# A logits copy moved behind the next chunk's normalising, and two constants loaded at the start of the kernel

### Which function is being tuned?

```python
h = tok(x, ...)                              # image patches, two matmuls
h = concatenate([h, table[x_txt]], axis=1)   # 16 x 141 tokens of width 256
h = h + selective_scan_block(layernorm(h))
h = h + ternary_ffn(layernorm(h))
h = h + attention(layernorm(h))              # see below
h = h + moe(layernorm(h))                    # 8 experts, top 2, capacity limited

# attention: 16 heads of 16; softmax weights and Cauchy weights, averaged
S = einsum('bhnd,bhmd->bhnm', Q, K) / 4
W_tau = softmax(S)
W_sigma = 1 / ((1 + abs(S) / beta) ** 2 + t ** 2); W_sigma /= W_sigma.sum(-1)
f = 0.5 * (W_tau @ V) + 0.5 * (W_sigma @ V)
y = f @ Wo.T + bo
out = x + ln_w * (y - mean(y)) * rsqrt(var(y) + 1e-5) + ln_b

# moe: x is the layernorm of h
logits = x @ router_w.T                      # 8 columns
probs = softmax(logits); top 2, renormalised; rank of each pair within its expert
combined = weighted sum of silu(x @ w1[e]) @ w2[e];  result = combined + x
```

### Which lines change?

The two constants of attention are loaded at the end of the embedding stage's list of loads, into tiles that live through the whole kernel; VectorE waits for them at the start of the stage of attention's inputs, so nobody waits for them in attention. The wait on the last two stores of values moves from the end of one stage to the start of the next one's SyncE list, so that only the loads of values stand behind it. In the finish stage ScalarE's list is reordered: a chunk's logits are copied after the next chunk's `xs` and before the next chunk's `H`.

```diff
@@ embed, SyncE
             for name in WEIGHTS:
                 sp.dma_start(k.weights[name][:], dram[name]).then_inc(k.weights_in, 16)
+            sp.dma_start(k.head_rows[:], dram["head_rows"]).then_inc(k.heads_in, 16)
+            sp.dma_start(k.head_sum[:], dram["head_sum"]).then_inc(k.heads_in, 16)
@@ attention_inputs
-        v_stored = [k.sem(f"s6_v_stored{n}") for n in range(2)]
+        v_stored = k.values_out
@@ VectorE
+            dve.wait_ge(k.heads_in, 32)
@@ SyncE
                     sp.dma_start(k.v_dram.rearrange("(t p) d -> p t d", p=P)[:, ds(2 * TC * i + TC * n, TC), :],
                                  vs[:, n]).then_inc(v_stored[n], 16)
-            for n in range(2):
-                sp.wait_ge(v_stored[n], 16 * (NCH // 2) + 16)
@@ attention
-        hself = k.sb(c, "s7_head_rows_f32", [HG, P])
-        hsum = k.sb(c, "s7_head_sum", [P, 2, P])
+        hself, hsum = k.head_rows, k.head_sum
@@ SyncE
-            sp.dma_start(hself[:], k.dram["head_rows"]).then_inc(const, 16)
-            sp.dma_start(hsum[:], k.dram["head_sum"]).then_inc(const, 16)
+            for n in range(2):
+                sp.wait_ge(k.values_out[n], 16 * (NCH // 2) + 16)
@@ GpSimd
-            pool.wait_ge(const, 32)
@@ TensorE
-            pe.wait_ge(const, 32)
@@ ScalarE
-            act.wait_ge(const, 32)
@@ finish, ScalarE
+            def keep_logits(u):
+                act.wait_ge(logits_ready, u + 1)
+                nc.scalar.activation(lg[:, TC * u:TC * u + TC, :], here.rearrange("p (t e) -> p t e", e=E),
+                                     ACT.Copy).then_inc(kept, 1)
+
             for u in range(NCH):
                 act.wait_ge(params, 2 * u + 2)
                 if u >= RS:
...
                 for j in range(TC):
                     nc.scalar.activation(xs[:, u % RS, j, :], k.H[:, TC * u + j, :], ACT.Identity,
                                          scale=hrs[:, u, j:j + 1], bias=shift[:, u, j:j + 1]).then_inc(xs_ready, 1)
+                if u:
+                    keep_logits(u - 1)
                 act.wait_ge(xs_ready, TC * u + TC)
...
                 for m in range(DM):
                     nc.scalar.activation(xT[:, m, :], ps[:, 6 + m, 0:CW], ACT.Copy).then_inc(xT_ready, 1)
-                act.wait_ge(logits_ready, u + 1)
-                nc.scalar.activation(lg[:, TC * u:TC * u + TC, :], here.rearrange("p (t e) -> p t e", e=E),
-                                     ACT.Copy).then_inc(kept, 1)
+            keep_logits(NCH - 1)
```

More of the change, by code:

```diff
@@ L1146, in attention @@
         hsel = k.sb(c, "s7_head_rows", [HG, P], BF16)
-        hself = k.sb(c, "s7_head_rows_f32", [HG, P])
-        hsum = k.sb(c, "s7_head_sum", [P, 2, P])
+        hself, hsum = k.head_rows, k.head_sum
         tb = k.sb(c, "s7_tb2", [P, 2])
         tbb = k.sb(c, "s7_tb", [P, 2])
-        names = ("const", "tb1", "hsel", "kb", "vb", "scores", "max", "abs", "t1", "cm", "t2", "nm", "shifted", "exp",
+        names = ("tb1", "hsel", "kb", "vb", "scores", "max", "abs", "t1", "cm", "t2", "nm", "shifted", "exp",
                  "sq", "ln", "cauchy", "exp_summed", "cauchy_summed", "sums", "lz", "rz", "parts")
-        (const, tb1, hsel_ready, kb_ready, vb_ready, scores, max_ready, abs_ready, t1_ready, cm_ready, t2_ready,
+        (tb1, hsel_ready, kb_ready, vb_ready, scores, max_ready, abs_ready, t1_ready, cm_ready, t2_ready,
          nm_ready, shifted, exp_ready, sq_ready, ln_ready, cauchy, exp_summed, cauchy_summed, sums, lz_ready, rz_ready,
@@ L1999, in program @@
         k.v_dram = nc.dram_tensor("values", (NP, D), F32, kind="Internal").ap()
+        k.head_rows, k.head_sum = k.sb(ctx, "head_rows", [HG, P]), k.sb(ctx, "head_sum", [P, 2, P])
         k.bo_rows = k.sb(ctx, "bo_rows", [P, D], BF16)
@@ L2009, in program @@
                 for n, s in (("w_gate", (DM, INNER)), ("w_up", (DM, INNER)), ("w_down", (FM, D)))}
-        k.const_in, k.weights_in = k.sem("const_in"), k.sem("weights_in")
+        k.const_in, k.weights_in, k.heads_in = k.sem("const_in"), k.sem("weights_in"), k.sem("heads_in")
+        k.values_out = [k.sem(f"values_out{n}") for n in range(2)]
         k.rows_in = [k.sem(f"expert_rows_in{n}") for n in range(2)]
```

### Where does the old version spend its time?

The page is one execution under the profiler, slowest core; times in us unless marked ns, Lnnn a source line. Parts: engine busy times, 40 slices in busy tenths (PEclk is TensorE's granted clock), DMA queues, the critical chain, the costliest instruction groups (busy, mean ns, idle before and its releaser), DMA issues. The chain is left out here.

```text
span 1201.3 us, 17942 instructions
## 1 busy us (share of the span) xinstructions
PE 987.9 (82%) x5434; PEld 782.2 (65%) x5434; DVE 727.2 (61%) x1565; ACT 570.2 (47%) x894; POOL 497.0 (41%) x408
## 2 busy tenths in 40 slices
PE   6959975995367497699999999976427999999996
PEld 2537753664144365477777777755417999999996
DVE  1565875552799632477777777737346556666541
ACT  1427992221577332366666665613505443455440
POOL 7020004442000053555655566412026777777663
PEclk9969996998599699699999999988557999999998
DMA  9400000000000001924453453211314433444422
GB/s 329 149 0 1 0 0 1 0 1 0 1 0 0 0 27 60 115 41 67 51 79 58 60 77 49 32 40 53 106 32 150 111 70 84 112 110 112 95 26 25
DMA packets 49693, 69.79 MB, mean 58 GB/s; under 512 B 10235, under 2 KB 41877, under 8 KB 47221
## 3 DMA queue, kind: packets, MB, share of 16 engines
q1 hardware_dynamic: 39542, 55.03, 19.9%
q0 software_dynamic: 10112, 14.27, 7.0%
HBM read 56.26 MB, written 13.01 MB: 58 GB/s over the span
## 5 line engine op out<-in xcount | busy, mean ns | idle before, releaser
L1248 PE MATMUL ps<-s_exp_and_cauchy,s_value_blocks 128*128 128x282 f32 x576 | 161.8, 418 | 3.3 <-issue 3.3
L1216 POOL TENSOR_TENSOR s_value_blocks<-s_values,s_head_sum 128x1024 f32<-128x1024 f32 x32 | 75.6, 2363 | 132.7 <-PE ps L1280 127.3
L1861 ACT ACTIVATE fT<-ps 128x360 f32<-128x360 f32 x128 | 62.5, 488 | 130.5 <-PE ps L1727 122.0
L1248 PEld LDWEIGHTS ps<-s_exp_and_cauchy,s_value_blocks 128*128 128x128 f32 x576 | 104.3, 193 | 26.5 <-issue 3.9
L1965 POOL DMA_INDIRECT out_dram<-s_out,s_out_row x48 | 84.5, 1760 | 62.9 <-DVE s_out L1925 55.2
L1727 PE MATMUL ps<-s_w_high,s_hidden_low 128*120 128x256 f32 x384 | 107.7, 280 | 0.0
L1727 PE MATMUL ps<-s_w_high,s_hidden_high 128*120 128x256 f32 x384 | 107.6, 280 | 0.0
L1727 PE MATMUL ps<-s_w_low,s_hidden_high 128*120 128x256 f32 x384 | 107.5, 280 | 0.0
L1771 DVE TENSOR_TENSOR s_hidden_low<-fT,s_hidden_high 128x360 fp32r<-128x360 f32 x64 | 73.2, 1152 | 38.1 <-ACT s_hidden_high L1862 38.0
L1236 PE MATMUL ps<-qT,s_key_blocks 128*128 (+1 forms) x576 | 83.1, 301 | 9.8 <-POOL s_key_blocks L1207 9.8
L1236 PEld LDWEIGHTS ps<-qT,s_key_blocks 128*128 128x128 f32 x576 | 76.3, 201 | 21.8 <-issue 21.8
(11 more groups left out here) (303 smaller groups left out, 2379.9 us busy)
## 6 DMA issues: line engine op xcount, KB each, us to landing
s_values<-values SPq DMA_DIRECT2D x128, 128.0 KB, 3.9
expert_w<-in_w_dram SPq DMA_DIRECT2D x8, 1024.0 KB, 5.3
s_w<-in_w_dram SPq DMA_DIRECT2D x8, 1024.0 KB
patches<-in_patches_dram SPq DMA_DIRECT2D x2, 1536.0 KB, 12.5
values<-s_v SPq DMA_DIRECT2D x6, 384.0 KB, 2.5
token_rows<-s_x SPq DMA_DIRECT2D x6, 384.0 KB, 2.6
out_dram<-H SPq DMA_DIRECT2D x6, 384.0 KB, 2.5
s_values<-values SPq DMA_DIRECT2D x128, 16.0 KB, 3.9
```

The lines of the kernel that those rows point to most:

```text
L1216: nc.gpsimd.tensor_tensor(vb[:, n, 0:NKC - 1, :], v8[:, slot, 0:NKC - 1, cols], same_head, ALU.mult).then_inc(vb_ready, 1)
L1248: nc.tensor.matmul(o_pw, vb[:, n, j, :], pw[:, n, j, :], start=(j == 0), stop=(j == NKC - 1), skip_group_check=True)
L1861: nc.scalar.activation(hid[:, r % RING, :], ps[:, H_BANKS[r % NB], 0:HC], ACT.Silu)
```

### How fast was the old version?

| | |
|---|---|
| time of the profiled execution | 1203.07 us (span 1201.3 us) |
| busy: PE, DVE, ACT, POOL | 987.9, 727.2, 570.2, 497.0 us |
| mean granted TensorE clock | 0.906 |
| store of values, 384 KB, issue to landing | 2.5 us (median of 6) |
| load of values, 128 KB, issue to landing | 3.9 us (median of 128) |

### What was expected?

TensorE was taken to wait at both places and to pace attention, with VectorE's routing chain passing on the finish gain. 1202.3 - 5.0 (attention) - 3.0 (finish) = 1194.3 us; predicted 1194.2 us, range 1191.0 to 1198.0.

### Faster or slower?

About level: a run takes 0.44% less time than it did.

The changed kernel takes 1196.98 us (median of 4, 1196.2 to 1197.2) against 1201.67 us for the kernel before; the ratio is 0.9956, 95% interval 0.9945 to 0.9968, so 5.3 us less (3.8 to 6.6). The forecast was 1194.2 us.

A forecast was written before the change was run, and what follows sets the result against it.

The forecast's parts named there:

- The finish stage: Finish stage, chunks 3 to 5: normalising the next chunk inside ScalarE's idle time drops 1.6 us from two steps, net 3.0 us.
- The boundary: Entrance of attention: with the store wait moved, the stage starts about 1 us after VectorE's last addition, near 475.1, not 477.8.
- The constants: Start of attention: with constants already there, first score matmul near 478.1, 5.2 us earlier; about 5 us reaches the end.
- The loads of values: Start of attention: loads move some 2 us, GpSimd's first values product from 491.25 to about 489, still ahead of its use.
- The clock: Finish stage: denser work could lift TensorE's clock and give another 1 to 2 us.
- The way to the other side: Start of attention: TensorE's half-speed stretch some 10 us longer, gain gone, about 1204 us; chance of slower 0.02.

### Why was the prediction right in its direction and range, and where it missed?

The measured 5.3 us (0.9956, 0.9945 to 0.9968) is two thirds of the forecast 8.0 us. The time of 1196.98 us is inside 1191.0 to 1198.0 us, near its upper end.

The main cause of the 5.3 us: the logits copy no longer delays the next chunk's normalising in the last steps of the finish stage (with that alone the kernel took 1198.65 us against 1202.16 us, ratio 0.9974, 3.1 us less), and attention no longer waits at its entrance for a store to land (2.6 to 2.8 us by the traces). The constants loaded early, the third part of the change, give 0.05 to 0.35 us inside attention by the traces. The times divide attention's share otherwise (see what is left open). The forecast's own parts add up to 1194.3 us, and it gave 1194.2.

**The finish stage: right.** It was forecast that the normalising of the next chunk drops into ScalarE's idle time before the logits copy, worth 3.0 us, only in the last chunks. The last two steps from one logits copy to the next went from 7.05 to 5.51 us each, and what lies ahead of them in the stage gave 0.2 us. The last copy, for which VectorE's routing waits, came 3.3 us sooner after the end of attention's work on ScalarE.

**The boundary: right, 0.5 us short.** It was forecast that the stage starts about 1 us after VectorE's last addition once the queue doesn't wait for the stores, 2.7 us sooner. VectorE's first instruction came about 1.6 us after the end of that group of three additions, where it had been 3.8 us: 2.2 us sooner. This part reached the end of attention. With the wait moved but the constants loaded late, attention's last work on ScalarE came 325.4 us after those additions, where the two kernels with the wait in its old place have 328.0 and 328.2 us. Early constants and moved wait together, without the reordered copy, took 1199.31 us, ratio 0.998, 2.4 us less.

**The constants: the step that failed.** It was forecast that the first score matmul starts 5.2 us earlier and that "about 5 us of it" reach the end, because TensorE paces what follows. The constants did bring the first score 2.5 us closer to the stage's start (3.0 instead of 5.6 us). But in unit 1 it isn't TensorE that sets the pace; it waits for a chain that starts with the landing of the first values and runs through GpSimd and VectorE. GpSimd forms its products on keys and values in the order of its list, VectorE sums the chunks of unit 0 before it negates the maxima of unit 1, and the sums wait for GpSimd's products. After the change a sum of 0.31 us took 2.40 us, TensorE's pause before the shift of unit 1 grew from 2.51 to 4.79 us, and the exponential of unit 1 came 27.12 us after the stage's start, where it had been 27.10. In the three kernels with early constants and the lists otherwise as they were, the negation starts 11.41 us after GpSimd's first product on values, and in the three with late constants 12.06 or 12.07 us after it, however early the first score was. So the main cause of the shortfall is this: the head start from the early constants is used up in a collision of VectorE's sums with GpSimd's products.

With the negation put ahead of the sums, and nothing else, the pause was 0.36 us, the last unit's exponential came 4.0 us sooner (302.13 instead of 306.10 us from the start of the stage), and the kernel took 1192.86 us. About 2 us of these 4.0 us would be had without the early constants too, as the pause of before was already 2.51 us (an estimate from the two pauses; it was not run). With GpSimd's products on keys moved ahead of those on values instead, the sum was back at 0.31 us and that exponential came at 303.34 us, though the kernel's time, 1197.17 us, did not show it: its profiled execution lost 3 us in the finish stage, at a lower granted clock. With the constants loaded late again the exponential came at 306.36 us, where the kernels with early ones have 306.02 to 306.32.

The Trainium skill, "SBUF — State Buffer", "Who interferes with whom", states that a VectorE instruction with two SBUF inputs contends with a GpSimd instruction that reads SBUF, and that the one that comes second waits for the whole of the other. The trace agrees: the sum of 2.40 us started at 499.73, inside a GpSimd product that ran from 499.35 to about 502.0, and ended just behind it. VectorE's reduction from PSUM, which has no SBUF input, took 1.48 us also beside a GpSimd product.

**The loads of values: moved less than forecast, and not harmless.** About 2 us was forecast, from 491.25 to 489; it came to 490.65. As the profiled execution of the changed kernel ran 0.9 us late ahead of attention, the miss is about 0.7 us by these two traces. The forecast took the values to be early enough for TensorE's use of them, and they were; what it left out is that GpSimd's later products, and through them VectorE's sums and the negation of unit 1, stand behind them. With the negation moved they came as late, counted from the stage's start, and held nothing back.

**The clock: no gift.** The 1 to 2 us hoped for from denser work in the finish stage did not come. Over the steps from chunk 3 on, the granted clock stayed at 0.50, the lower level of 1.2 GHz, as before. The way to the other side, a half-speed stretch at the start of attention some 10 us longer, did not come either: the score matmuls of unit 2 took 4.60 us where they had taken 3.82, but they took 4.60 us also with attention's code as before.

**Left open.** Whether the two loads added to the embedding stage cost anything. VectorE's last addition ahead of attention started at 470.33, 471.75 and 472.80 us in the three profiled kernels without them, and between 471.90 and 473.72 us in the five with them; the ranges overlap, and one execution of each doesn't settle 1 to 2 us. And what the early constants are worth in the time: the changed kernel took 1197.02 us with them and 1198.80 us with the constants loaded late, and nine of the ten executions of the latter were longer than each of the four of the former, while the traces show 0.05 to 0.35 us inside attention. The profiled execution with late constants took 3.1 us longer in the finish stage, with the same code there, at a lower granted clock. From attention's last work on ScalarE to the last logits copy the six profiled kernels with the reordered copy took 61.7 to 62.0 us (four) or 64.8 to 64.9 us (two), and the two without it 65.0 and 68.1 us. What decides between the two lengths, and so whether late constants bring the longer one about, was not found out.

### What carries over to other kernels?

Before a head start at a stage's entrance is counted, follow the first two or three units, not the steady one: there the pace is set by which engine's list has the needed instruction behind others. Look for instructions of VectorE with two SBUF inputs under a running GpSimd product, and put what another engine waits for ahead of them. Find out, too, which load's landing stands at the head of that chain: a head start elsewhere doesn't pass it. And count a stage's inner dates from its own first instruction, or scatter from ahead of it passes for an effect.

### What was not expected of the hardware?

A VectorE product of 128 x 2 numbers took 2.33 us instead of 0.16 us because it started 0.01 us after a GpSimd product of 2.33 us; the wait stands in the trace as busy time of the instruction, not as idle time before it, so VectorE's busy sum grew from 727.2 to 731.5 us with the same 1565 instructions in it.

TensorE's clock moved the end of identical code by 1.7 to 3 us. The last unit's 18 matmuls took 6.21 us (clock 0.57) or 4.52 us (1.00), and the projections of chunks 4 and 5 with what lies between took 13.5 or 10.6 us.

From the exponential of unit 2 to that of unit 31, 29 units of attention took 267.13 or 267.14 us in all eight profiled kernels: what is lost or won at the front of this pipeline comes through unchanged.
